# Attention output projection: 32 tiles written out in place of a loop, weights loaded in the stage before, two copies a tile removed

## The chip, the cores and the metric

The kernel runs on one core of one Trainium2 chip (trn2). The metric is the device time of one launch in microseconds. The kernel before took 1389.25 us as the median of three runs (1389.2 to 1391.12). All arrays are float32 unless said otherwise.

## The reference, cut to what matters

The program is a two-layer network on 4096 tokens of 256 features: a state-space mixer, a mixture of 16 experts with 4 chosen, an attention over 512-token sequences with a sparse pattern, and a second mixture of 16 experts with 2 chosen. Each of the four adds its input and is followed by a layer norm without gain. The change lies in the third, in its last lines and in the first lines of the fourth:

```python
out = out.transpose(0, 2, 1, 3).reshape(Bsz, t_len, d)      # attention, 4096 x 256 in all
attn = out @ Wo.T + bo
x = _layernorm(x + attn, axis=-1)                           # the tiles called xo, or x3
logits = x_flat @ Wr + br                                   # 16 logits a token, bias added later
# second experts: h = x_flat @ W1[e] + b1[e]; layernorm; gelu; @ W2[e] + b2[e]
```

## The kernel before, in words

The program is a chain of stages, and in each every engine has its own list of instructions inside an `nc.Block()`. All engines meet at a barrier at a block's end. Inside, they are ordered by semaphores alone. `attend` (L1706) computes the attention and leaves its result `o` in the left half of the buffer `qk` (`o` = `qk[:, :, 0:256]`). The right half receives the residual `x2b` by one DMA late in `attend`. `attend_out` (L2101) is the stage of the change. The dispatch of the second experts follows it.

`attend_out` takes 32 tiles of 128 tokens by 256 features (`BL` = 32). For tile t:

- ScalarE copies `o[t]` to `oc` (L2216).
- TensorE transposes `oc` in two halves into `pT` (L2180), ScalarE copies that to `oT` (L2222), and TensorE multiplies `oT` by the projection `ao_w` into `pO` (L2187).
- GpSimd adds the bias to the residual, `xb` = `x2b[t]` + `ao_bias` (L2162).
- VectorE adds: `res` = `pO` + `xb` (L2253), takes the statistics `st` (L2255), the mean and variance `mv` (L2257), and adds epsilon, `var` (L2258). GpSimd raises it to the power -1/2, `rs` (L2157). VectorE normalizes to `xo` (L2266).
- TensorE transposes `xo` into `pX` (L2194), ScalarE copies that to `xT` (L2227), TensorE forms the 16 logits in `pG` (L2201), and ScalarE copies them out (L2235). ScalarE also copies `xo` to `x3`, which is the buffer `x` (L2229).
- The sync engine SP stores `xo` to device memory (L2142). Once a tile it also issues one 256 KB load of the second experts' weights (L2139, by the names `R<-in_W`).

The order on each engine is that of `steps` (L433). It writes out the first tiles and the last, and between them puts a hardware loop (`eng.Fori`, L441) whose body holds two steps. Inside the loop, addresses and semaphore targets are computed in registers. `hold` (L60) puts a semaphore increment of its own in front of an instruction. All tile buffers are rings of two. `Chain` (L35) makes VectorE wait for its own preceding instruction, which `res` to `st`, `st` to `mv` and `mv` to `var` need. In one step, VectorE does `res(t)`, `st`, `mv`, `var`, then `xo(t-1)`. A later `res(t)` waits for the `xo` that stands just in front of it (`dve.wait_ge(xo_done, t + 1)`, two counts being given ahead).

The stage begins with the load of `ao_w` and `ao_bias` (L2130, L2131). TensorE and GpSimd wait for both.

Of the kernel before, what the change touches and what calls it, by code (L numbers as in the profile page):

```python
# [15 lines left out]
P = 128  # L16
# [1689 lines left out]
def attend(nc, T, W):  # L1706
    with ExitStack() as ctx:
# [83 lines left out]
        with ExitStack() as pctx, nc.Block() as block:  # L1791
# [309 lines left out]
def attend_out(nc, T, W):  # L2101
    with ExitStack() as ctx:
# [6 lines left out]
        oT = [sb(f"oT{i}", [P, KD, P]) for i in range(2)]  # L2109
        rs_ = [sb(f"res{i}", [P, D]) for i in range(2)]  # L2110
        xo = [sb(f"xo{i}", [P, D]) for i in range(2)]
        xT = [sb(f"xT{i}", [P, KD, P]) for i in range(2)]
        st = [sb(f"st{i}", [P, 6]) for i in range(2)]
        mv = [sb(f"mv{i}", [P, 2]) for i in range(2)]
        var = [sb(f"var{i}", [P, 1]) for i in range(2)]
        rs = [sb(f"rs{i}", [P, 1]) for i in range(2)]
        o, x2b, x3, ident = T["o"], T["x2b"], T["x1"], T["ident"]
        x2_in, w_in = T["x2_in"], S("w_in")
        oc_done, oT_full, oT_done, y_full, res_done, own_sem = (S("oc"), S("oT_full"), S("oT"), S("y_full"), S("res"), S("own"))
        var_done, rs_done, xo_done, xT_full, xT_done, g_full, lg_done = (S("var"), S("rs"), S("xo"), S("xT_full"),  # L2120
                                                                       S("xT"), S("g_full"), S("lg"))
        xb_done, x3_done, stored = S("xb"), S("x3"), [S(f"stored{i}") for i in range(2)]

        with ExitStack() as pctx, nc.Block() as block:
# [3 lines left out]
            @block.sync  # L2128
            def _(sp):
                sp.dma_start(w[:, :, :], W["woT"].rearrange("(k p) n -> p k n", p=P)).then_inc(w_in, 16)  # L2130
                sp.dma_start(bias[:, :], W["bo"].partition_broadcast(P)).then_inc(w_in, 16)  # L2131
                sp.wait_ge(w_in, 32)
                for i in range(2):
                    sp.sem_inc(stored[i], 16)

                def body(s, h, q, on):

                    for dst, src in (((T["w1"], W["W1"]), (T["w2b"], W["W2"]))[q],):
                        sp.dma_start(dst[:, bass.ds(h, 1), :, :], src.rearrange("e (k p) n -> p e k n", p=P)[:, bass.ds(h, 1), :, :]  # L2139
                                     ).then_inc(T["w1_in"], 16)  # L2140
                    sp.wait_ge(xo_done, s + 3)
                    sp.dma_start(T["x3_d"].rearrange("(p i) d -> p i d", i=BL)[:, bass.ds(s, 1), 0:D]  # L2142
                                 .rearrange("p i d -> p (i d)"), xo[q][:, :]).then_inc(stored[q], 16)
                steps(sp, BL, 0, 2, body)
                for i in range(2):
                    sp.wait_ge(stored[i], 16 * (BL // 2 + 1))

            @block.gpsimd
            def _(pool):
                pool.wait_ge(x2_in, 16)  # L2150
                pool.wait_ge(w_in, 32)

                def body(s, h, q, on):
                    if on(3):
                        t, r = s - 3, (q - 3) % 2
                        pool.wait_ge(var_done, t + 1)
                        pool.tensor_tensor(rs[r][:, :], var[r][:, :], T["half"][:, 0:1], ALU.pow).then_inc(rs_done, 1)  # L2157
                    if on(0):

                        pool.wait_ge(res_done, s + 1)  # L2160
                        hold(pool, T)
                        pool.tensor_tensor(xb[q][:, :], x2b[:, bass.ds(s, 1), :].rearrange("p a d -> p (a d)"),  # L2162
                                           bias[:, :], ALU.add).then_inc(xb_done, 1)
                steps(pool, BL, 3, 2, body)

            @block.tensor
            def _(pe):
                pe.sem_inc(oT_full, 2)
                pe.sem_inc(y_full, 2)
                pe.sem_inc(xT_full, 2)  # L2170
                pe.sem_inc(g_full, 2)
                pe.wait_ge(w_in, 32)

                def body(s, h, q, on):
                    if on(1):
                        t, r = s - 1, (q - 1) % 2
                        pe.wait_ge(oc_done, t + 1)
                        pe.wait_ge(oT_done, t + 1)
                        for k in range(KD):
                            mm = pe.transpose(pT[r][:, k * P:(k + 1) * P], oc[r][:, k * P:(k + 1) * P], ident[:, :])  # L2180
                        mm.then_inc(oT_full, 1)
                    if on(2):
# [3 lines left out]
                        for k in range(KD):  # L2186
                            mm = pe.matmul(pO[r][:, 0:D], oT[r][:, k, :], w[:, k, :], start=k == 0, stop=k == KD - 1)  # L2187
# [530 lines left out]
```

## Time and profile before

| | us |
|---|---|
| median of 3 runs (lowest, highest) | 1389.25 (1389.2, 1391.12) |
| the profiled execution's own time | 1391.19 |
| its span | 1389.4 |
| last instruction of the attention on VectorE ends | 980.9 |
| first issue of this stage (SP, L2130) | 981.42 |
| first issue of the next block (SP, L2674) | 1058.61 |

The span is the time between the first and last instruction of the profiled execution, and what lies around it is 1.8 us. The profiled execution was slower than the median of the runs by 1.9 us. The stage takes 77.2 us of the span. VectorE (DVE in the rows), TensorE (PE), ScalarE (ACT) and GpSimd (POOL) each have a row for busy time in the page. PEld is TensorE's weight load, which overlaps with its matmuls. A float32 matmul stands as two records, so the four records of `pO` for one tile are two matmuls.

### The profile page before, as it was taken

To read this page: it belongs to the slowest core of one execution; us is meant where nothing else is said; L and a number is where in the kernel's file an instruction comes from. 1 tells how busy PE (TensorE), PEld (TensorE's weight loads), DVE (VectorE), ACT (ScalarE), POOL (GpSimd) and SP (SyncE) were. 2 spreads that over 40 slices of the span, in tenths; PEclk is the share of its full clock that TensorE was granted. 3 is DMA by queue.
4 is the path that set the end of the run, shared out by engine and by line. 5 is a ranking of instruction groups with operands and counts; after the bars stand their busy time and mean duration, and the time that the engine had idled before them with its cause. 6 is when DMAs were issued, how large, how long until landed. Compare 5 with 4: busy or idle time off the path is not lost. (4 is left out here: it accounts for less than half of the span.)

```text
span 1389.4 us, 22716 instructions
## 1 busy us (share of the span) xinstructions
PE 1127.7 (81%) x4693; PEld 734.5 (53%) x4693; DVE 901.6 (65%) x2712; ACT 567.9 (41%) x1424; POOL 577.1 (42%) x581
## 2 busy tenths in 40 slices
PE   6999946986889999997798879948594489999910
PEld 2443325984568888875443335423473267777700
DVE  4666654746934444442788886667677777777737
ACT  3554535523635555543233320001362346555623
POOL 0000002111065555552777749028362147777623
PEclk9999977987889999998999999979796599999965
DMA  6000012129045555565444423220364123333363
GB/s 200 1 0 0 0 37 87 63 66 316 4 131 159 158 161 158 160 145 198 146 133 133 133 90 46 54 85 0 99 186 154 33 69 107 107 103 105 93 239 149
DMA packets 111127, 149.65 MB, mean 108 GB/s; under 512 B 37327, under 2 KB 90927, under 8 KB 110143
## 3 DMA queue, kind: packets, MB, share of 16 engines
q1 hardware_dynamic: 90306, 90.13, 20.0%
q0 software_dynamic: 20736, 58.49, 15.8%
q8 instruction: 41, 0.67, 0.2%
q14 instruction: 44, 0.36, 0.1%
HBM read 100.49 MB, written 48.08 MB: 107 GB/s over the span
## 5 line engine op out<-in xcount | busy, mean ns | idle before, releaser
L761 POOL DMA_INDIRECT e_xg<-x_d,slot_tok x144 | 136.7, 949 | 134.0 <-DVE e_wcol L859 96.1
L798 PE MATMUL e_pH<-R,e_xT 128*128 x576 | 153.6, 390 | 2.1 <-DVE e_xT L854 1.6
L1361 POOL DMA_INDIRECT R<-y_d,slot_of x128 | 126.6, 989 | 60.7 <-issue 38.1
L2309 POOL DMA_INDIRECT e_xg<-x_d,slot_tok x80 | 77.6, 970 | 72.6 <-SPq L2299 34.4
L798 PEld LDWEIGHTS e_pH<-R,e_xT 128*128 128x128 f32 x576 | 99.2, 192 | 15.9 <-issue 6.9
L864 DVE TENSOR_TENSOR e_hh<-e_sg,e_pH 128x128 f32<-128x128 f32 x144 | 41.5, 288 | 88.5 <-ACT e_sg L828 87.4
L854 DVE COPY e_xT<-e_pX 128x256 f32<-128x256 f32 x144 | 61.1, 424 | 50.0 <-PE e_pX L788 31.5
L838 ACT ACTIVATE e_yo<-e_pY,e_wcol 128x256 f32<-128x256 f32 x144 | 68.4, 475 | 58.6 <-DMA y_d<-e_yo 40.8
L2314 POOL DMA_INDIRECT y_d<-e_yo,slot_dst x80 | 79.4, 993 | 30.0 <-issue 21.3
L427 POOL TENSOR_TENSOR mx_y_rs<-mx_y_var,half 128x32 f32<-128x32 f32 x1 | 5.4, 5434 | 205.1 <-DVE mx_y_var L418 205.1
L2342 PE MATMUL e_pH<-R,e_xT 128*128 x320 | 87.1, 396 | 4.3 <-DVE e_hb L2451 3.0
L2359 PE MATMUL e_pY<-R,e_hT 128*128 x320 | 90.5, 405 | 0.0
L811 PE MATMUL e_pY<-R,e_hT 128*128 x288 | 86.9, 384 | 0.0
L238 PE MATMUL mx_pA<-x,mx_w_in 128*128 x128 | 60.0, 624 | 14.8 <-ACT mx_work L306 8.1
L2378 ACT ACTIVATE e_xT<-e_pX 128x256 f32<-128x256 f32 x80 | 30.7, 384 | 95.5 <-PE e_pX L2334 95.5
L828 ACT ACTIVATE e_sg<-e_pH 128x128 f32<-128x128 f32 x144 | 39.9, 277 | 73.1 <-PE e_pH L798 72.3
L2387 ACT ACTIVATE e_hT<-e_pHT,be,g 128x128 f32<-128x128 f32 x160 | 64.8, 454 | 5.8 <-issue 3.0
L1545 PE MATMUL c_pQ<-w_qkv,c_lhs 128*128 128x512 f32 x128 | 65.3, 633 | 0.6 <-ACT c_lhs L1583 0.6
L2342 PEld LDWEIGHTS e_pH<-R,e_xT 128*128 128x128 f32 x320 | 56.6, 197 | 11.9 <-issue 6.4
L1896 POOL TENSOR_TENSOR R<-w_qkv,x 128x256 f32<-128x256 f32 (+1 forms) x20 | 36.0, 1839 | 62.4 <-DVEq L2074 62.4
L788 PE MATMUL e_pX<-ident_sb,e_xg 128*128 128x128 f32 x288 | 56.1, 277 | 6.6 <-DMA e_xg<-x_d,slot_tok 6.2
L2359 PEld LDWEIGHTS e_pY<-R,e_hT 128*128 128x128 f32 x320 | 54.2, 189 | 13.7
(375 smaller groups left out, 2652.7 us busy)
## 6 DMA issues: line engine op xcount, KB each, us to landing
y_d<-e_yo SPq DMA_DIRECT2D x144, 128.0 KB
R<-in_W SPq DMA_DIRECT2D x32, 256.0 KB
R<-y_d SPq DMA_DIRECT2D x16, 512.0 KB, 11.1
x<-in_x SPq DMA_DIRECT2D x1, 4096.0 KB, 14.3
x_d<-mx_work SPq DMA_DIRECT2D x8, 512.0 KB, 3.0
x<-x_d SPq DMA_DIRECT2D x8, 512.0 KB, 8.2
R<-in_w13T SPq DMA_DIRECT2D x1, 4096.0 KB, 17.0
R<-in_rope SPq DMA_DIRECT2D x4, 1024.0 KB, 11.5
```

The source lines that it names most:

```text
L761: pool.indirect_dma_start(xg[t % 8][:, :], None, T["x1_d"], bass.IndirectOffsetOnAxis(ap=T["slot_tok"][:, t:t + 1], axis=0)).then_inc(x_in ...
L798: mm = pe.matmul(pH[r][:, 0:D], xT[r][:, k, :], w, start=k == 0, stop=k == KD - 1)
L811: pe.matmul(pY[r][:, 0:D], hT[r][:, :], w, start=True, stop=True).then_inc(y_full, 1)
L838: act.activation(yo[r][:, :], pY[r][:, 0:D], ACT.Identity, scale=wcol[(q - 3) % 8][:, :]).then_inc(y_done, 1)
L854: dve.tensor_copy(xT[r][:, :, :].rearrange("p k n -> p (k n)"), pX[r][:, 0:D]).then_inc(xT_done, 1)
L1361: pool.indirect_dma_start(yg[t % RING][:, k * D:(k + 1) * D], None, T["y_d"], bass.IndirectOffsetOnAxis(ap=T["slot_of"][:, t, k:k + 1], ax ...
L1545: mm = pe.matmul(pQ[u % 2][:, :], lhs[u % 2][:, k, :], w[:, k, 0:2 * D], start=False, stop=k == KD - 1)
L2309: pool.indirect_dma_start(xg[s % 8][:, :], None, T["x3_d"], bass.IndirectOffsetOnAxis(ap=T["slot_tok"][:, s:s + 1], axis=0)).then_inc(x_in ...
L2314: pool.indirect_dma_start(T["y_d"], bass.IndirectOffsetOnAxis(ap=T["slot_dst"][:, t:t + 1], axis=0), yo[t % YO][:, :], None).then_inc(y_st ...
L2342: mm = pe.matmul(pH[r][:, 0:D], xT[r][:, k, :], row(w1[:, :, k, :], e), start=k == 0, stop=k == KD - 1)
L2359: mm = pe.matmul(pY[r][:, 0:D], hT[r][:, k, :], row(w2[:, :, k, :], e), start=False, stop=k == KD - 1)
L2387: ins = act.activation(hT[r][:, k, :], pHT[r][:, k * P:(k + 1) * P], ACT.Gelu, scale=g1[:, k, bass.ds(e, 1)], bias=be1[:, k, bass.ds(e, 1)])
```

## The change

1. The two loads of `Wo` and `bo` are issued in `attend`, after the three count tables and in front of SP's wait for `far_done`. They go to the buffers `w13s` and `w2s`, which the first expert layer's shared expert has done with. A new semaphore `wo_in` tells of them. `attend_out` no longer issues them.
2. All 32 tiles are written out on all five engines, with addresses and semaphore targets as constants. There is no loop, no register arithmetic and no `hold`.
3. TensorE transposes directly from `o` (which lies in `qk`), so `oc` is gone. VectorE writes the normalized tile directly to `x3`, so `xo` and ScalarE's copy of it are gone. SP stores from `x3`. The semaphore of the normalized tile is still `xo_done`.
4. `xb` and `res` are rings of four, and `mv`, `var` and `rs` have one column for each tile. `res(t)` waits for `xo(t-4)` instead of the one just in front. The normalizing instruction waits for `rs_done` alone; its waits for the old store, `xT_full` and `x3_done` are gone.
5. TensorE's transpose of the normalized tile comes at step t+5 (before, t+4), its logits at t+6 (before, t+5). GpSimd adds `xb` in front of the power in each step.

```diff
@@ attend, block.sync @@
+                sp.dma_start(T["w13s"][:, :, :], W["woT"].rearrange("(k p) n -> p k n", p=P)).then_inc(T["wo_in"], 16)
+                sp.dma_start(T["w2s"][:, :], W["bo"].partition_broadcast(P)).then_inc(T["wo_in"], 16)
                 sp.wait_ge(far_done, 6)
@@ attend_out @@
-        w = sb("w", [P, KD, D])
-        bias = sb("bias", [P, D])
-        xb = [sb(f"xb{i}", [P, D]) for i in range(2)]
-        oc = [sb(f"oc{i}", [P, D]) for i in range(2)]
-        rs_ = [sb(f"res{i}", [P, D]) for i in range(2)]
-        xo = [sb(f"xo{i}", [P, D]) for i in range(2)]
+        w, bias = T["w13s"], T["w2s"]
+        xb, res = ([sb(f"{nm}{i}", [P, D]) for i in range(RING)] for nm in ("xb", "res"))
...
@@ block.sync @@
-                sp.dma_start(w[:, :, :], W["woT"].rearrange("(k p) n -> p k n", p=P)).then_inc(w_in, 16)
-                sp.dma_start(bias[:, :], W["bo"].partition_broadcast(P)).then_inc(w_in, 16)
...
-                steps(sp, BL, 0, 2, body)
+                for t in range(BL):
+                    dst, src = ((T["w1"], W["W1"]), (T["w2b"], W["W2"]))[t % 2]
+                    sp.dma_start(dst[:, t // 2, :, :], src.rearrange("e (k p) n -> p e k n", p=P)[:, t // 2, :, :]).then_inc(T["w1_in"], 16)
+                    sp.wait_ge(xo_done, t + 1)
+                    sp.dma_start(T["x3_d"].rearrange("(p i) d -> p i d", i=BL)[:, t, 0:D], x3[:, t, :]).then_inc(stored, 16)
+                sp.wait_ge(stored, 16 * BL)
@@ block.gpsimd @@
-                steps(pool, BL, 3, 2, body)
+                for s in range(BL + 2):
+                    if s < BL:
+                        if s >= RING:
+                            pool.wait_ge(res_done, s - RING + 1)
+                        pool.tensor_tensor(xb[s % RING][:, :], x2b[:, s, :], bias[:, :], ALU.add).then_inc(xb_done, 1)
+                    if s >= 2:
+                        t = s - 2
                         pool.wait_ge(var_done, t + 1)
+                        pool.tensor_tensor(rs[:, t:t + 1], var[:, t:t + 1], T["half"][:, 0:1], ALU.pow).then_inc(rs_done, 1)
@@ block.tensor @@
-                    if on(1):
-                        t, r = s - 1, (q - 1) % 2
-                        pe.wait_ge(oc_done, t + 1)
-                        pe.wait_ge(oT_done, t + 1)
...
-                steps(pe, BL, 5, 2, body)
+                pe.wait_ge(T["wo_in"], 32)
+                for s in range(BL + 6):
+                    if s < BL:
+                        if s >= 2:
+                            pe.wait_ge(oT_done, s - 1)
+                        for k in range(KD):
+                            mm = pe.transpose(pT[s % 2][:, k * P:(k + 1) * P], o[:, s, k * P:(k + 1) * P], ident[:, :])
+                        mm.then_inc(oT_full, 1)
+                    if 0 <= s - 1 < BL:
+                        t = s - 1
                         pe.wait_ge(oT_done, t + 1)
+                        if t >= 2:
+                            pe.wait_ge(res_done, t - 1)
                         for k in range(KD):
+                            mm = pe.matmul(pO[t % 2][:, 0:D], oT[t % 2][:, k, :], w[:, k, :], start=k == 0, stop=k == KD - 1)
+                        mm.then_inc(y_full, 1)
+                    if 0 <= s - 5 < BL:
+                        t = s - 5
+                        pe.wait_ge(xo_done, t + 1)
...
+                    if 0 <= s - 6 < BL:
+                        t = s - 6
                         pe.wait_ge(xT_done, t + 1)
...
@@ block.scalar @@
-                        hold(act, T)
-                        act.activation(oc[q][:, :], o[:, bass.ds(s, 1), :].rearrange("p a d -> p (a d)"),
-                                       ACT.Identity).then_inc(oc_done, 1)
...
-                        act.activation(x3[:, bass.ds(t, 1), :].rearrange("p a d -> p (a d)"), xo[r][:, :],
-                                       ACT.Identity).then_inc(x3_done, 1)
...
@@ block.vector @@
-                        dve.wait_ge(xo_done, t + 1)
-                        dve.tensor_tensor(rs_[r][:, :], pO[r][:, 0:D], xb[r][:, :], ALU.add).then_inc(res_done, 1)
...
-                        hold(dve, T)
...
-                        dve.wait_ge(stored[r], (h + (q - 3) // 2 + 1) * 16)
-                        dve.wait_ge(xT_full, t + 1)
-                        dve.wait_ge(x3_done, t + 1)
-                steps(dve, BL, 5, 2, body)
+                own = Chain(dve, own_sem)
+                for s in range(BL + 4):
+                    if 0 <= s - 3 < BL:
+                        t = s - 3
+                        dve.wait_ge(rs_done, t + 1)
+                        dve.tensor_scalar(x3[:, t, :], res[t % RING][:, :], mv[:, t, 0:1], rs[:, t:t + 1],
+                                          ALU.subtract, ALU.mult).then_inc(xo_done, 1)
+                    if 0 <= s - 1 < BL:
+                        t = s - 1
+                        dve.wait_ge(y_full, t + 1)
                         dve.wait_ge(xb_done, t + 1)
+                        if t >= RING:
+                            dve.wait_ge(xo_done, t - RING + 1)
+                        dve.tensor_tensor(res[t % RING][:, :], pO[t % 2][:, 0:D], xb[t % RING][:, :], ALU.add).then_inc(res_done, 1)
+                        dve.wait_ge(res_done, t + 1)
+                        own.step(dve.bn_stats(st[t % 2][:, :], res[t % RING][:, :]))
+                        own.step(dve.bn_aggr(mv[:, t, :], st[t % 2][:, :]))
+                        dve.tensor_scalar(var[:, t:t + 1], mv[:, t, 1:2], EPS, None, ALU.add).then_inc(var_done, 1)
```


TensorE, in this stage (`ao_` is its prefix, the number behind a name its buffer). One round of the loop before, with the turn of the loop:

```order
L2180 MATMUL ao_pT0<-ident_sb,ao_oc0 128x128 x2
L2184 REGISTER_ALU
L2187 MATMUL ao_pO1<-ao_w,ao_oT1 128x256 x2
L2194 MATMUL ao_pX1<-ident_sb,ao_xo1 128x128 x2
L2201 MATMUL ao_pG0<-w_route,ao_xT0 128x16 x2
L441 REGISTER_ALU
L441 COMPARE_AND_BRANCH
```

And now, two of the written steps:

```order
L2153 MATMUL ao_pT1<-ident_sb,qk 128x128 x2
L2161 MATMUL ao_pO0<-w13s,ao_oT0 128x256 x2
L2169 MATMUL ao_pX0<-ident_sb,x 128x128 x2
L2177 MATMUL ao_pG1<-w_route,ao_xT1 128x16 x2
L2153 MATMUL ao_pT0<-ident_sb,qk 128x128 x2
L2161 MATMUL ao_pO1<-w13s,ao_oT1 128x256 x2
```

The matmuls and their order within a step are the same. Their sources are `qk` and `x` instead of `ao_oc` and `ao_xo`, and the register rows and the branch are gone.

VectorE, in this stage. One round of the loop before, with its turn:

```order
L2253 TENSOR_TENSOR ao_res1<-ao_pO1,ao_xb1 128x256
L2255 BN_STATS ao_st1<-ao_res1 128x6
L50 ISA
L2257 BN_AGGR ao_mv1<-ao_st1 128x2
L50 REGISTER_ALU
L2258 TENSOR_SCALAR ao_var1<-ao_mv1 128x1
L2263 REGISTER_ALU
L2266 TENSOR_SCALAR ao_xo0<-ao_res0,ao_mv0,ao_rs0 128x256
L441 REGISTER_ALU
L441 COMPARE_AND_BRANCH
```

And now:

```order
L2217 TENSOR_TENSOR ao_res3<-ao_pO1,ao_xb3 128x256
L2219 BN_STATS ao_st1<-ao_res3 128x6
L2220 BN_AGGR ao_mv<-ao_st1 128x2
L2221 TENSOR_SCALAR ao_var<-ao_mv 128x1
L2209 TENSOR_SCALAR x<-ao_res2,ao_mv,ao_rs 128x256
L2217 TENSOR_TENSOR ao_res0<-ao_pO0,ao_xb0 128x256
```

The five instructions of a tile stand in the order of before. The last of them reads `ao_res2` while the next writes `ao_res0`; before, a ring of two made these the same buffer.

SP, in the stage before (`attend`), as it stands now:

```order
L1800 DMA w_qkv<-in_cnt 128x1280
L1800 DMA w_qkv<-in_cntc 128x448
L1800 DMA at_cntf<-in_cntf 64x124
L1801 DMA w13s<-in_woT 128x2x256
L1802 DMA w2s<-in_bo 128x256
L1804 DMA far_d<-R 128x1536
```

The two loads at L1801 and L1802 stood at the head of the changed stage before.

## Rows read from the trace of the kernel before

**Rows 1.** Start of the stage, timeline: start us, us, engine, line, operation, [idle before <-releaser]

```profile
981.80 0.72 ACT L2216 ACTIVATE ao_oc<-qk 128x256 f32<-128x256 f32 x2 [11.43 <-PEq L2168]
984.88 1.12 PE L2180 MATMUL ao_pT<-ident_sb,ao_oc 128*128 128x128 f32 x4 [16.71 <-DMA ao_bias<-in_bo]
988.15 0.42 DVE L2253 TENSOR_TENSOR ao_res<-ao_pO,ao_xb 128x256 f32<-128x256 f32 x1 [7.23 <-PE ao_pO L2187]
```

**Rows 2.** Windows: stretch, length, busy (x) by engine, PEclk, DMA share, GB/s

```profile
985.00:989.00 4.00, 3.95 (x12) 3.00 (x13) 0.81 (x2) 1.69 (x6) 1.64 (x3) 0.50 0.23 66
989.00:995.00 6.00, 4.68 (x27) 3.56 (x27) 4.46 (x16) 2.59 (x9) 4.00 (x7) 0.96 0.21 65
1010.00:1025.00 15.00, 14.33 (x87) 10.74 (x85) 11.66 (x37) 10.07 (x37) 9.41 (x16) 1.00 0.62 186
```

**Rows 3.** Line L2253 (ao_res), once a tile: durations, first and last start

```profile
L2253 DVE TENSOR_TENSOR ao_res<-ao_pO,ao_xb x32: 423/425/426, 988.2 to 1052.1; 128x256 f32<-128x256 f32 x32
```

**Rows 4.** VectorE timeline, the second tile and one whole round ahead of the loop

```profile
989.97 0.42 DVE L2253 TENSOR_TENSOR ao_res<-ao_pO,ao_xb 128x256 f32<-128x256 f32 x1 [0.42 <-PE ao_pO L2187]
...
991.96 0.42 DVE L2253 TENSOR_TENSOR ao_res<-ao_pO,ao_xb 128x256 f32<-128x256 f32 x1
992.41 0.43 DVE L2255 BATCH_NORM_STATS2 ao_st<-ao_res 128x6 f32<-128x256 f32 x1
992.99 0.18 DVE L2257 BATCH_NORM_AGGREGATE ao_mv<-ao_st 128x2 f32<-128x6 f32 x1
993.20 0.15 DVE L2258 TENSOR_SCALAR ao_var<-ao_mv 128x1 f32<-128x1 f32 x1
993.39 0.41 DVE L2266 TENSOR_SCALAR ao_xo<-ao_res,ao_mv,ao_rs 128x256 f32<-128x256 f32 x1
993.93 0.42 DVE L2253 TENSOR_TENSOR ao_res<-ao_pO,ao_xb 128x256 f32<-128x256 f32 x1
```

**Rows 5.** TensorE timeline, one round of the loop

```profile
1043.90 0.44 PE L2194 MATMUL ao_pX<-ident_sb,ao_xo 128*128 128x128 f32 x2 [0.15 <-DVE ao_xo L2266]
1044.18 0.52 PE L2201 MATMUL ao_pG<-w_route,ao_xT 128*128 128x16 f32 x4
1044.59 0.41 PE L2180 MATMUL ao_pT<-ident_sb,ao_oc 128*128 128x128 f32 x2
1044.83 1.09 PE L2187 MATMUL ao_pO<-ao_w,ao_oT 128*128 128x256 f32 x4
```

**Rows 6.** VectorE timeline elsewhere: two stretches of the first combine, one of the last

```profile
818.01 0.42 DVE L1446 TENSOR_TENSOR c_pair<-c_pair 128x256 f32<-128x256 f32 x1
818.35 0.41 DVE L1449 SCALAR_TENSOR_TENSOR R<-c_pQ,R 128x256 f32<-128x256 f32 x1
...
820.48 0.15 DVE L1471 TENSOR_SCALAR c_var<-c_mv 128x1 f32<-128x1 f32 x1
820.55 0.68 DVE L1440 TENSOR_TENSOR R<-c_pQ,R 128x512 f32<-128x512 f32 x1
...
1342.45 0.43 DVE L2507 BATCH_NORM_STATS2 c_st<-x 128x6 f32<-128x256 f32 x1
1342.91 0.18 DVE L2509 BATCH_NORM_AGGREGATE c_mv<-c_st 128x2 f32<-128x6 f32 x1
```

**Rows 7.** TensorE timeline in the second experts, four matmuls 256 wide and what follows

```profile
1200.09 1.03 PE L2342 MATMUL e_pH<-R,e_xT 128*128 x4
1200.95 0.38 PE L2350 MATMUL e_pHT<-ident_sb,e_hn 128*128 128x128 f32 x2
```

**Rows 8.** End of the stage, timeline: the last ao_xo, and the next block's first issue

```profile
1054.27 0.41 DVE L2266 TENSOR_SCALAR ao_xo<-ao_res,ao_mv,ao_rs 128x256 f32<-128x256 f32 x1 [0.29 <-DMA x_d<-ao_xo]
...
1058.61 0.34 SPq L2674 DMA_DIRECT2D b<-in_b  x1
```

**Rows 9.** Waits of the SP queue from 815 to 1060: total us, times, longest

```profile
SPq L1802 <- POOL R L1878: 11.1, 1, 11.1
```

**Rows 10.** Waits in the second experts, 1110 to 1330: total us, times, longest

```profile
PEld e_pH L2342 <- issue: 6.4, 9, 1.8
```

More of the change, by code:

```diff
@@ L2101, in attend_out @@
 def attend_out(nc, T, W):
+    RING = 4
     with ExitStack() as ctx:
@@ L2148, in _ @@
+                sp.wait_ge(stored, 16 * BL)
             @block.gpsimd
             def _(pool):
[L2150 to L2155, printed above, removed]
-                        pool.wait_ge(var_done, t + 1)
[L2157 to L2163, printed above, removed]
@@ L2192, in body @@
+                    if 0 <= s - 6 < BL:
+                        t = s - 6
                         pe.wait_ge(xT_done, t + 1)
+                        if t >= 2:
+                            pe.wait_ge(lg_done, t - 1)
                         for k in range(KD):
-                            mm = pe.transpose(pX[r][:, k * P:(k + 1) * P], xo[r][:, k * P:(k + 1) * P], ident[:, :])
-                        mm.then_inc(xT_full, 1)
-                    if on(5):
-                        t, r = s - 5, (q - 5) % 2
-                        pe.wait_ge(xT_done, t + 3)
-                        pe.wait_ge(lg_done, t + 1)
-                        for k in range(KD):
-                            mm = pe.matmul(pG[r][:, 0:E_], xT[r][:, k, :], T["w_route"][:, k, :], start=k == 0, stop=k == KD - 1)
+                            mm = pe.matmul(pG[t % 2][:, 0:E_], xT[t % 2][:, k, :], T["w_route"][:, k, :], start=k == 0, stop=k == KD - 1)
@@ L2237, in _ @@
-                steps(act, BL, 6, 2, body)
-                act.wait_ge(lg_done, BL + 2)
-                act.wait_ge(x3_done, BL + 2)
+                for s in range(BL + 7):
+                    if s < BL:
+                        act.wait_ge(oT_full, s + 1)
+                        if s >= 2:
+                            act.wait_ge(y_full, s - 1)
+                        act.activation(oT[s % 2][:, :, :].rearrange("p k n -> p (k n)"), pT[s % 2][:, 0:D],
+                                       ACT.Identity).then_inc(oT_done, 1)
+                    if 0 <= s - 5 < BL:
+                        t = s - 5
+                        act.wait_ge(xT_full, t + 1)
+                        if t >= 2:
+                            act.wait_ge(g_full, t - 1)
+                        act.activation(xT[t % 2][:, :, :].rearrange("p k n -> p (k n)"), pX[t % 2][:, 0:D],
+                                       ACT.Identity).then_inc(xT_done, 1)
+                    if 0 <= s - 7 < BL:
+                        t = s - 7
+                        act.wait_ge(g_full, t + 1)
+                        act.activation(T["logits"][:, t, :], pG[t % 2][:, 0:E_], ACT.Identity).then_inc(lg_done, 1)
@@ L2241, in _ @@
+                act.wait_ge(lg_done, BL)
             @block.vector
             def _(dve):
[L2243 to L2267 removed]
```

91 lines of the change are left out of this document (12 added, 79 removed).

## The prediction

> **What bounds the stage now.** I read the timeline at the start of the stage first, then the windows of the stage, then the timelines of the two busiest engines for one tile, and last the end of the stage. Other stages matter only as sources of durations.
>
> The start: ScalarE works at 981.80, released by TensorE's sequencer, so TensorE's list was running then. TensorE itself starts at 984.88, and the row names the load of `ao_bias` as what ended the wait [rows 1]. The first `res` starts at 988.15. In between, TensorE was granted 0.50 of its clock, 1.2 GHz, and from 989 on nearly 2.4 GHz [rows 2].
>
> The rate: `res` runs once a tile, 32 times, from 988.2 to 1052.1 [rows 3]. The second one starts at 989.97 [rows 4]. That leaves 30 periods in 62.1 us, 2.07 us each. Two engines fill such a period almost wholly.
> - VectorE: the round that starts at 991.96 takes 1.97 us without a loop [rows 4]. Its steps, start to start, are `res` to `st` 0.45, `st` to `mv` 0.58, `mv` to `var` 0.21, `var` to `xo` 0.19, and `xo` to the next `res` 0.54.
> - TensorE: the round at 1043.90 has `pX` to `pG` 0.28, `pG` to `pT` 0.41, `pT` to `pO` 0.24, and `pO` busy to 1045.92 [rows 5]. The sum is 2.02 us, and it started with a wait for `xo`.
>
> So each waits for the other in turn: `pX` for `xo`, and `res` for `pO`. No other engine is near: in a window of 15 us ScalarE is busy 10.07, GpSimd 9.41, and the DMA engines 0.62 [rows 2].
>
> **The change part by part.**
>
> *Weights in `attend`.* The two loads are queued on SP behind the three tables and ahead of the store of `far`, for which SP waited 11.1 us on GpSimd [rows 9]. Two more issues fit in that wait, so they cost nothing. Without that cover each would delay the far scores by its issue time, some 0.4 us. The destination is free and its last reader in the first experts is long past. In the stage TensorE can begin when its list begins: 984.88 - 981.80 = **3.1 us earlier**. GpSimd's `xb` starts earlier as well. Its 0.7 us are hidden behind the first transposes. What is late next is the slow clock. The 3.27 us from the first transpose to the first `res` stay, as does the 1.82 us from the first to the second `res` [rows 1, 4], since TensorE will again have been idle and will start at half clock. If it were not, that would be a gain; I give it none.
>
> *VectorE's period.* Nothing is removed from its five instructions. The gaps change.
> - `st` to `mv`: `hold` goes. In the last combine the same pair, with the same wait on its own result but no `hold`, takes 0.46 us [rows 6], against 0.58.
> - `xo` to `res`: the wait for the instruction just in front becomes one for `xo` four tiles ago. In the first combine two instructions of the same length without such a wait start 0.34 us apart [rows 6]. If nothing is gained it is 0.54.
> - `var` to `xo`: four waits become one. A short instruction followed by an unrelated one shows 0.07 [rows 6]. If nothing is gained it is 0.19.
>
> The lower bound is 0.45 + 0.46 + 0.21 + 0.07 + 0.34 = 1.53 us, the upper 1.97. These rows show a next instruction starting before the reported end of the one in front, where it does not wait on it. The Trainium skill says otherwise in VectorE: DVE Perf Modes, section The DRAIN you can't avoid: the next operation can't start until the pipe is empty, and a semaphore after each operation costs nothing extra. By that rule `xo` to `res` would stay 0.54 and `var` to `xo` 0.19, and the sum would be 1.85 us or more. The trace bears out the shorter gap. I take 1.55.
>
> *TensorE's period.* The twelve records of a tile stay. What goes is the wait ahead of `pX`: it now stands three `pO` behind what `xo(t)` needs. The last step, `pO` to `pX` without a wait, is not shown in this stage. In the second experts four such records are followed by the next group 0.86 us after their start [rows 7]. So the period is 0.28 + 0.41 + 0.24 + 0.86 = 1.79, taken as **1.80 us**. The lower bound is 1.48: in the window of 15 us its weight loads are busy 10.74 us [rows 2], or 0.716 x 2.07 a tile, and they follow one another. The upper bound is 2.02, the round of now. I take 1.80, since each of its four gaps is one that the engine showed with nothing missing. TensorE then is the slower of the two, at 1.80 against 1.55, and sets the rate. `res(t)` waits for `pO(t)`, and `pO(t)` only for `res(t-2)`, which is long done.
>
> Thirty periods: 30 x (2.07 - 1.80) = **8.1 us**. VectorE's lower bound, 1.53, is above TensorE's, so the bounds of the stage are 1.53 and 2.0: 16.2 and 2.1 us.
>
> *ScalarE.* Two copies of 0.4 us a tile go. Its instructions stand beside the others' work, and neither `res` nor `pX` waited for it [rows 4, 5]; this alone is worth nothing. If it stayed, it would still fit in 1.80 us.
>
> *The end.* The last `xo` waited 0.29 us for an old store [rows 8]; that goes. From its start to the next block's first issue it is 4.3 us, a chain of transpose, copy, logits and the last store. It loses at most some waiting in line. I take **0.4 us** for both, with bounds 0 and 0.9.
>
> *SP.* It issues the same two transfers a tile. 384 KB a tile in 1.80 us instead of 2.07 is 218 GB/s instead of about 186-190. At a share of 0.62 for 186 [rows 2] that would be 0.73, and nothing in the stage but the last store waits for a landing. Cost nothing.
>
> *After the stage.* All of it moves by the same amount; the weights of the second experts are issued before the stage ends, as now.
>
> The sum: 3.1 + 8.1 + 0.4 = 11.6 us. The profiled execution goes from 1391.2 to 1379.6 us, its span from 1389.4 to 1377.8. The median of the runs was 1.9 us below the profiled one, and it goes from 1389.25 to **1377.7 us**.
>
> **The rivals.**
>
> *VectorE keeps the bound.* If waits that are satisfied cost what the waits of now cost, its period stays between 1.85 and 1.97. That gives 30 x 0.10 to 0.22 = 3.0 to 6.6 us, with 3.5 us for start and end: 1379.2 to 1382.8 us. For it speaks that `xo` to `res` has been 0.54 or 0.55 in each round, whatever TensorE did, and that three semaphores still stand ahead of `res`. Against it are the pairs of the first combine. By the Trainium skill's rule on the pipe (above) it would be this one, at 1379.2.
>
> *The transfers set the rate.* If 186 GB/s were the ceiling, the 32 x 393 KB = 12.6 MB would take 67.6 us from the first issue at 981.5 to 1049.1. With the wait for the last store the next block would start near 1049.7, 8.9 us earlier than now: 1380.4 us. Against it: the share is 0.62.
>
> *Slower than before: instruction supply.* 26 tiles that were turns of a loop are now read once each on five engines. In the second experts, also written out, TensorE's waits that the profile can't name reach 1.8 us [rows 10]. If such a stall came in this stage whenever an engine crosses into a new piece of its list, and each moved the path, eight of them (14.4 us) would turn the gain of 11.6 into a loss of 2.8 us, which is the 0.2% that a measurement of this kernel can tell from no change. With ten of them, 18 - 11.6 = 6.4 us slower: 1395.7 us. Against it: those waits came 9 times in 220 us with 6.4 us in total, and two engines that stall at different times partly cover each other.
>
> *The change doesn't do what it says.* The start could stay where it is, if something else holds TensorE until 984.9. Then 3.1 us are missing: 1380.8 us. Against it: ScalarE was released at 981.80 by TensorE's own list.
>
> **How the numbers follow.** The forecast, TensorE at 1.75 to 1.88 us a tile, has 0.5; its own range is 1376 to 1380 us. VectorE's bound has 0.27, the transfers 0.05, the late start 0.05, a period below 1.75 has 0.08, and stalls of the instruction supply 0.05, of which 0.03 end above 1392. The range of 1374.5 to 1383.0 us reaches from a period of 1.70 to VectorE at 1.97, and leaves out less than 2 in 10. Faster by over 0.2% (below 1386.5) is 0.94, within 0.2% 0.03, slower 0.03.
>
> **What would show it.** In the changed profile: the first transpose near 981.8 and the first `res` near 985.1; `res` 31 times about 1.80 us apart with VectorE idle 0.2 us and more before it, released by `pO`; TensorE without a wait ahead of `pX`; `xo` to `res` possible in 0.34 us; the next block's first issue near 1047.0. The prediction is wrong if `res` starts 1.9 us apart without waiting for `pO`, if TensorE's clock is granted at 0.50 beyond the first tiles, or if unnamed waits of a microsecond stand on TensorE or VectorE.

## The result and the profile after

| | before | changed |
|---|---|---|
| median, us | 1389.22 (4 runs) | 1373.97 (4 runs, 1369.24 to 1376.83) |
| the profiled execution's own time | 1391.19 | 1373.46 |
| its span | 1389.4 | 1371.6 |
| first issue of the stage on SP | 981.42 | 979.90 |
| first issue of the next block | 1058.61 | 1040.68 |
| stage, between the two | 77.19 | 60.78 |
| from there to the end of the span | 330.79 | 330.92 |

The ratio of the changed kernel to the one before is 0.9884, with a 95% interval of 0.9867 to 0.9900. That is 16.1 us of 1389.2 (13.9 to 18.5). The stage alone is 16.4 us shorter in the profile. What follows it is unchanged. The 1.5 us ahead of it are not the change's: in all kernels below the first issue of the stage lies between 975.3 and 987.3 us, and the same changed kernel profiled a second time had it at 982.1. The stage is therefore the better ruler.

The timeline of the changed kernel at the start (start us, us, engine, line, operation, idle before and its releaser), to be set beside [rows 1]:

```profile
978.65 0.76 DVE L2099 TENSOR_TENSOR qk<-qk,at_fb 128x256 f32<-128x256 f32 x2
...
979.96 1.09 PE L2153 MATMUL ao_pT<-ident_sb,qk 128*128 128x128 f32 x4 [13.29 <-PEq L1791]
...
983.20 0.42 DVE L2217 TENSOR_TENSOR ao_res<-ao_pO,ao_xb 128x256 f32<-128x256 f32 x1 [3.79 <-PE ao_pO L2161]
```

The first transpose now begins 0.55 us after the attention's last instruction (979.41), where it began 3.96 us after it (980.92 and 984.88). Its row names TensorE's own sequencer at the end of the block of `attend` (L1791), no longer a load. To the first `res` it is 3.24 us, as before.

The windows (stretch, length, busy by engine in the order PE, PEld, DVE, ACT, POOL, then PEclk, DMA share, GB/s), against [rows 2]:

```profile
980.00:984.00 4.00, 3.95 (x12) 3.00 (x13) 0.76 (x2) 1.14 (x3) 2.09 (x3) 0.50 0.21 66
984.00:988.00 4.00, 4.00 (x22) 3.36 (x21) 3.11 (x13) 1.16 (x4) 2.63 (x4) 0.91 0.09 30
...
1005.00:1020.00 15.00, 15.00 (x108) 13.73 (x107) 13.26 (x45) 7.55 (x27) 11.93 (x18) 1.00 0.82 244
```

The clock again starts at 0.50. In the middle of the stage TensorE is busy 15.00 of 15 us, where it was 14.33, and its weight loads fill 13.73 of them, where they filled 10.74. The transfers run at 244 GB/s, so 186 was no ceiling. The full 15.00 does not by itself say that TensorE sets the rate: `ring2_hold` below shows it too, and there VectorE is the slower one.

The line of `res`, against [rows 3], and one round of VectorE near the front of the stage, against [rows 4]:

```profile
L2217 DVE TENSOR_TENSOR ao_res<-ao_pO,ao_xb x32: 415/424/426, 983.2 to 1033.9; 128x256 f32<-128x256 f32 x32
```

```profile
989.68 0.42 DVE L2217 TENSOR_TENSOR ao_res<-ao_pO,ao_xb 128x256 f32<-128x256 f32 x1
...
990.13 0.43 DVE L2219 BATCH_NORM_STATS2 ao_st<-ao_res 128x6 f32<-128x256 f32 x1
...
990.59 0.18 DVE L2220 BATCH_NORM_AGGREGATE ao_mv<-ao_st 128x2 f32<-128x6 f32 x1
...
990.80 0.15 DVE L2221 TENSOR_SCALAR ao_var<-ao_mv 128x1 f32<-128x1 f32 x1
990.88 0.40 DVE L2209 TENSOR_SCALAR x<-ao_res,ao_mv,ao_rs 128x256 f32<-128x256 f32 x1
...
991.20 0.42 DVE L2217 TENSOR_TENSOR ao_res<-ao_pO,ao_xb 128x256 f32<-128x256 f32 x1
```

Start to start the gaps are 0.45, 0.46, 0.21, 0.08 and 0.32: a round of 1.52 us. The 31 periods between the `res` are 1.91, then eleven of 1.52 or 1.53, one of 1.64, seventeen of 1.70 or 1.71, and a last one of 1.54. All 30 after the first take 48.84 us, where they took 62.16.

A round of TensorE where the period is 1.70, against [rows 5]:

```profile
1005.56 0.41 PE L2153 MATMUL ao_pT<-ident_sb,qk 128*128 128x128 f32 x2
...
1005.81 1.03 PE L2161 MATMUL ao_pO<-w13s,ao_oT 128*128 128x256 f32 x4
...
1006.47 0.36 PEld L2169 LDWEIGHTS ao_pX<-ident_sb,x 128*128 128x128 f32 x2
...
1006.68 0.38 PE L2169 MATMUL ao_pX<-ident_sb,x 128*128 128x128 f32 x2
...
1006.90 0.52 PE L2177 MATMUL ao_pG<-w_route,ao_xT 128*128 128x16 f32 x4
...
1007.26 0.42 PE L2153 MATMUL ao_pT<-ident_sb,qk 128*128 128x128 f32 x2
```

The gaps are 0.25, 0.87, 0.22 and 0.36 us. The weights of `pX` are loaded at 1006.47, while `pO` is still multiplying. In the kernel before, that load could start only when `xo` was there.

VectorE in the same round:

```profile
1006.39 0.40 DVE L2209 TENSOR_SCALAR x<-ao_res,ao_mv,ao_rs 128x256 f32<-128x256 f32 x1
...
1006.88 0.42 DVE L2217 TENSOR_TENSOR ao_res<-ao_pO,ao_xb 128x256 f32<-128x256 f32 x1
```

`pO` ends at 1006.84 and `res` starts at 1006.88. That is 0.49 us after the instruction in front, where near the front of the stage it is 0.32. So TensorE sets the rate here.

The end of the stage, against [rows 8] and the last logits of the kernel before, which the first line shows:

```profile
1057.74 0.18 ACT L2235 ACTIVATE logits<-ao_pG 128x16 f32<-128x16 f32 x1 [0.99 <-PE ao_pG L2201]
```

```profile
1036.44 0.50 SPq L2128 DMA_DIRECT2D x_d<-x  x1
...
1038.38 0.18 ACT L2199 ACTIVATE logits<-ao_pG 128x16 f32<-128x16 f32 x1 [0.69 <-PE ao_pG L2177]
1040.68 0.33 SPq L2623 DMA_DIRECT2D b<-in_b  x1
```

and the waits of the SP queue in it (total us, times, longest):

```profile
SPq L2118 <- DMA x_d<-x: 3.3, 1, 3.3
```

The last compute instruction ends at 1038.56, and the stage then still waits for its last store, which was issued at 1036.44 and took 0.50 + 3.3 us. From the last `res` to the end of the last logits it is 4.61 us, where it was 5.79 (1052.13 to 1057.92). From there to the next block it is 2.12 us, where it was 0.69.

### The profile page after: what moved, and what is told of

It reads as the page before. It is cut to its first block and busy times, and to the rows that moved or that the text cites. A ratio compares the mean times of both kernels' runs of the same rounds, so it can differ in the third digit from the quotient of the medians.

```text
span 1371.6 us, 21710 instructions
## 1 busy us (share of the span) xinstructions
PE 1115.9 (81%) x4693; PEld 733.7 (53%) x4693; DVE 905.9 (66%) x2712; ACT 550.5 (40%) x1360; POOL 569.8 (42%) x581
## 5 line engine op out<-in xcount | busy, mean ns | idle before, releaser
L238 PE MATMUL mx_pA<-x,mx_w_in 128*128 x128 | 60.6, 629 | 13.9 <-DMA x<-in_xT 7.0
L1848 PE MATMUL at_bank<-R,ident_sb 128*128 128x256 f32 x128 | 55.8, 610 | 8.9 <-DVE R L1909 6.4
```

## The experiments

Each was profiled, and timed against the kernel before. Times below are read from the timelines, in microseconds. Columns: from the stage's first issue to the first transpose, from there to the first `res`, from the first to the second, the 30 periods after it, from the last `res` to the next block's first issue, and their sum, the stage.

| kernel | to pT | to res 1 | res 1-2 | 30 periods | end | stage | ratio to before (95%) |
|---|---|---|---|---|---|---|---|
| before | 3.46 | 3.27 | 1.82 | 62.16 | 6.48 | 77.19 | |
| early_only | 0.49 | 3.24 | 1.37 | 62.09 | 6.47 | 73.66 | 0.9958 (0.9944 to 0.9973) |
| written_only | 3.83 | 3.27 | 1.98 | 59.88 | 6.94 | 75.90 | 0.9976 (0.9956 to 0.9996) |
| changed | 0.06 | 3.24 | 1.91 | 48.84 | 6.73 | 60.78 | 0.9884 (0.9867 to 0.9900) |
| after_again | 0.06 | 3.24 | 2.06 | 48.84 | 8.06 | 62.26 | 0.9878 (0.9854 to 0.9902) |
| lag3 | 0.06 | 3.24 | 1.77 | 53.84 | 6.02 | 64.93 | 0.9934 (0.9915 to 0.9953) |
| lag7 | 0.05 | 3.25 | 1.85 | 48.47 | 6.61 | 60.23 | 0.9892 (0.9865 to 0.9918) |
| ring2 | 0.05 | 3.25 | 1.97 | 52.72 | 7.18 | 65.17 | 0.9899 (0.9868 to 0.9930) |
| hold_back | 0.05 | 3.24 | 2.01 | 49.16 | 7.22 | 61.68 | 0.9877 (0.9848 to 0.9906) |
| ring2_hold | 0.05 | 3.24 | 2.06 | 55.75 | 6.13 | 67.23 | 0.9925 (0.9907 to 0.9943) |
| copies_back | 0.60 | 3.24 | 1.61 | 48.89 | 10.03 | 64.37 | 0.9895 (0.9878 to 0.9912) |
| w_ahead | 0.05 | 3.24 | 1.80 | 48.83 | 6.03 | 59.95 | 0.9860 (0.9844 to 0.9877) |
| warm_ahead | 0.05 | 2.94 | 1.88 | 48.84 | 5.45 | 59.16 | 0.9868 (0.9851 to 0.9884) |
| best | 0.06 | 2.05 | 1.21 | 48.84 | 5.04 | 57.20 | 0.9852 (0.9823 to 0.9881) |

The intervals of the ratios are some 4 to 9 us wide, so they can't tell neighbours apart. The 30 periods can: `changed`, `after_again`, `w_ahead`, `warm_ahead` and `best`, which don't differ there, agree within 0.01 us.

### One part of the change alone

`early_only` is the kernel before, with this in `attend`, and `attend_out` reading from there:

```diff
+                sp.dma_start(T["w13s"][:, :, :], W["woT"].rearrange("(k p) n -> p k n", p=P)).then_inc(T["wo_in"], 16)
+                sp.dma_start(T["w2s"][:, :], W["bo"].partition_broadcast(P)).then_inc(T["wo_in"], 16)
                 sp.wait_ge(far_done, 6)
```

> The kernel before, with only the two loads of Wo and bo moved into the attention. Theory A (three separate gains: the start, the round of TensorE, the lead at the front): TensorE's first transpose comes 0.5 us after the attention's last instruction on VectorE instead of 4.0, the period of res stays 2.07 us, the stage (first issue of it to first issue of the next block) is 73.8 us instead of 77.2, so 3.4 us. Rival (the first tiles are bound by something else): first res not more than 1 us earlier, time unchanged.

The first transpose came 1.39 us after the attention's last instruction (976.30 and 977.69) and not 0.5, since it still waits for ScalarE's copy to `oc`. So that stretch gives 2.97 us. Another 0.45 us came between the first and the second `res` (1.37 instead of 1.82), which the expectation had not counted. The stage is 3.5 us shorter and its middle unchanged. The start is a term of its own. That its size came out as expected is in part luck.

`written_only` is the kernel before with its loops written out:

```diff
-                steps(dve, BL, 5, 2, body)
+                written_out(BL, 5, 2, body)
```

(the same on the other four engines).

> The kernel before, with the five hardware loops of the stage written out and nothing else changed: rings of two, the copies, hold and the late weights stay. Theory A: the loop itself cost 0.08 to 0.10 us a tile; the period of res falls from 2.07 to 1.97-1.99, the round that VectorE showed ahead of the loop, and the stage shrinks by 2.5 to 3 us. Rival (the loop and its registers were the whole of it): the period falls to 1.70 and the stage by 11 us.

The 30 periods took 59.88 us instead of 62.16: nearly all are 1.97 to 1.99, the round that VectorE showed ahead of the loop [rows 4], and two are 2.34 and 2.17. The loops were 2.3 us, not the whole. The stage is only 1.3 us shorter, not 2.5 to 3, as its start, its second `res` and its end took 1.0 us more in this profile. TensorE's gap `pG` to `pT` fell with them:

```profile
1020.33 0.52 PE L2201 MATMUL ao_pG<-w_route,ao_xT 128*128 128x16 f32 x4
...
1020.70 0.42 PE L2180 MATMUL ao_pT<-ident_sb,ao_oc 128*128 128x128 f32 x2
```

It is 0.37 us here, against 0.41 in the loop [rows 5].

### The place of pX

`lag3` is the changed kernel with `pX` two steps earlier:

```diff
-                    if 0 <= s - 5 < BL:
-                        t = s - 5
+                    if 0 <= s - 3 < BL:
+                        t = s - 3
                         pe.wait_ge(xo_done, t + 1)
```

(the same for what follows it on TensorE and ScalarE).

> The changed kernel, with the transpose pX of the normalized tile two steps earlier (step t+3 instead of t+5), logits too. It then stands behind pO(t+2), as in the kernel before. Theory A: TensorE waits for xo ahead of each pX, can't load weights ahead, and xo -> pX -> pG -> pT -> pO -> res closes a ring: period 1.80 to 1.95 us, with the gap pX to pG 0.28 and pG to pT 0.41 as in the kernel before; the stage is 5 to 8 us longer than the changed kernel's 60.8. Rival (the distance is worth nothing, since TensorE is the slower engine anyway): period 1.70, stage within 1 us of 60.8.

Periods alternate between 1.70 and 1.92, and the 30 take 53.84 us, or 1.79 each. That is at the lower edge of what was expected; the stage is 4.2 us longer, not 5 to 8, because its end is 0.7 us shorter. A long round of TensorE:

```profile
1013.17 0.20 PEld L2169 LDWEIGHTS ao_pX<-ident_sb,x 128*128 128x128 f32 x2 [0.40 <-DVE x L2209]
1013.17 0.44 PE L2169 MATMUL ao_pX<-ident_sb,x 128*128 128x128 f32 x2
...
1013.44 0.52 PE L2177 MATMUL ao_pG<-w_route,ao_xT 128*128 128x16 f32 x4
...
1013.81 0.41 PE L2153 MATMUL ao_pT<-ident_sb,qk 128*128 128x128 f32 x2
```

The weight load waits 0.40 us for the normalized tile, starts together with its matmul, and `pX` to `pG` is 0.27 again. In rounds without the wait it is 0.22. So 0.28 in [rows 5] contained a weight load that nothing covered. `pG` to `pT` is 0.37 here too, not the 0.41 expected: the wait for `xo` does not lengthen that gap, the loop did.

`lag7` moves `pX` two steps later than the changed kernel.

> The changed kernel, with pX and the logits two steps later still (t+7, t+8). Theory A: TensorE's fast first steps (no pX, no pG) give it a lead that the ring of two pO caps, and VectorE runs at its own 1.52 us until the lead is used up; two more such steps: 13 or 14 periods of 1.52 at the front instead of 11, the rest 1.70, and two more steps to drain at the end (0.6 us each on TensorE, partly hidden behind VectorE's last tiles): stage within 0.7 us of 60.8. Rival (the fast front is something else, for example the DMA load of the first tiles): still 11 periods of 1.52.

Thirteen periods of 1.52 now stand at the front instead of eleven, so the 30 take 0.37 us less. TensorE's first steps have no `pX` and no `pG`. They put it ahead of VectorE, as far as the ring of two `pO` allows, and VectorE runs at its own 1.52 until that lead is used up at 0.18 us a tile. In `lag7` two such steps end in a wait for `res`, so the two further light steps add no lead, but the lead is used up two tiles later:

```profile
984.07 1.10 PE L2161 MATMUL ao_pO<-w13s,ao_oT 128*128 128x256 f32 x4 [0.18 <-DVE ao_res L2217]
```

### VectorE's terms

`ring2` sets `RING = 2`. `hold_back` puts the increment back. `ring2_hold` does both.

```diff
-    RING = 4
+    RING = 2
...
                         own.step(dve.bn_stats(st[t % 2][:, :], res[t % RING][:, :]))
+                        hold(dve, T)
```

> The changed kernel with rings of two instead of four, without hold. Theory A: xo to res goes from 0.34 back to 0.54 us, VectorE's round from 1.52 to 1.73, so that it is just above TensorE's 1.70: all 30 periods 1.73, 51.9 us instead of 48.8, stage 3.1 us longer. Rival (the ring is hidden behind TensorE): the first eleven periods change by less than 0.1 us, the rest 1.70, stage within 1 us.

> The changed kernel with hold back between st and mv, rings of four. Theory A: VectorE's round is 1.52 + 0.12 = 1.64 us, below TensorE's 1.70. TensorE's lead is used up at 0.06 us a tile instead of 0.18, so some 25 or all of the 30 periods are 1.64 instead of eleven of 1.52 and the rest 1.70: 49.3 to 49.6 us instead of 48.8, stage 0.5 to 0.8 us longer. Rival: 1.52 and 1.70 as before, since the rule on VectorE's pipe makes the increment free.

> The changed kernel, with rings of two instead of four and the semaphore increment of hold back between st and mv on VectorE. Theory A: VectorE's own round is 1.52 + 0.20 (xo to res 0.54 again) + 0.12 (st to mv 0.58 again) = 1.84 us, above TensorE's 1.70, so it sets the rate: stage about 30 x 1.84 - 48.8 = 6 us longer than 60.8, TensorE waiting for res. Rival (a satisfied wait costs nothing, as the rule on VectorE's pipe has it): period 1.70 and stage unchanged.

The timeline of `ring2`, and that of `hold_back`:

```profile
1002.35 0.40 DVE L2209 TENSOR_SCALAR x<-ao_res,ao_mv,ao_rs 128x256 f32<-128x256 f32 x1
1002.89 0.42 DVE L2217 TENSOR_TENSOR ao_res<-ao_pO,ao_xb 128x256 f32<-128x256 f32 x1
```

```profile
1001.05 0.43 DVE L2219 BATCH_NORM_STATS2 ao_st<-ao_res 128x6 f32<-128x256 f32 x1
1001.62 0.18 DVE L2221 BATCH_NORM_AGGREGATE ao_mv<-ao_st 128x2 f32<-128x6 f32 x1
```

A wait for the instruction just in front costs 0.54 - 0.32 = 0.22 us, and `hold` 0.57 - 0.46 = 0.11. With the ring of two every period is 1.74 or 1.75, one excepted at 2.11, and the 30 take 3.9 us more (expected 3.1). With `hold` they are about 1.63 for 26 periods, then three of 1.70 and one of 1.64, and take 0.3 us more. With both it is 1.86, and 6.9 us more. So the terms do not add by themselves: each counts only as far as it lifts VectorE above TensorE's 1.70, or eats the lead. What separates 1.86 from the 1.97 of `written_only` is `var` to `xo`, 0.07 instead of 0.18. No run changes that gap's waits alone, but `copies_back` below puts two of them back.

### The copies

`copies_back` puts both of ScalarE's copies back, `oc` two tiles ahead, rings of four, and lets the store wait for the copy to `x3`. On VectorE the normalizing instruction then waits for `x3_done` and `xT_full` of four tiles ago as well:

```diff
-                    sp.wait_ge(xo_done, t + 1)
+                    sp.wait_ge(x3_done, t + 1)
...
+                        act.activation(x3[:, t, :], xo[t % 4][:, :], ACT.Identity).then_inc(x3_done, 1)
...
+                        if t >= 4:
+                            dve.wait_ge(x3_done, t - 3)
+                            dve.wait_ge(xT_full, t - 3)
```

> The changed kernel, with both copies on ScalarE back: o to oc (a ring of four, two tiles ahead) and the normalized tile from xo (ring of four) to x3, which the store reads. Theory A: ScalarE had room (0.94 us of 1.70 busy, 1.77 with the copies is just above 1.70): period of res 1.75 to 1.85, as ScalarE becomes the slowest by a little, stage 1.5 to 5 us longer than 60.8. Rival (my prediction's: the copies stand beside the others' work and are worth nothing): period 1.70, stage within 0.5 us of 60.8.

The rival was right for the sum of the 30 periods: 48.89 us against 48.84. My 1.77 us for ScalarE added up reported durations. These overlap, and the window shows it busy (the fourth engine in the row) for 11.74 of 15 us:

```profile
1005.00:1020.00 15.00, 15.00 (x108) 13.66 (x108) 13.79 (x45) 11.74 (x46) 12.51 (x19) 1.00 0.79 235
```

So ScalarE takes 1.33 us of each 1.70, and the later periods are 1.70 as before. The periods at the front are not the same, though: four of 1.52 or 1.53, then ten of 1.57 or 1.58. The two added waits do that on VectorE, although what they wait for is four tiles old, and `var` to `xo` is 0.11 us instead of 0.07:

```profile
990.91 0.15 DVE L2236 TENSOR_SCALAR ao_var<-ao_mv 128x1 f32<-128x1 f32 x1
991.02 0.41 DVE L2224 TENSOR_SCALAR ao_xo<-ao_res,ao_mv,ao_rs 128x256 f32<-128x256 f32 x1
```

TensorE's lead then lasts longer, and the sum stays. The 3.3 us at the end are this experiment's own: its last store waits for a copy that stands several steps behind the tile, where the kernel before stored from `xo`.

### The end and the start of the stage

`w_ahead` issues the 256 KB weight loads six tiles ahead:

```diff
+                for t in range(6):
+                    weights(t)
                 for t in range(BL):
+                    if t + 6 < BL:
+                        weights(t + 6)
```

> The changed kernel, with the 32 weight loads of the second experts issued six tiles ahead, so that none is queued between the last stores. Theory A: the stage's last 2 us are the last store's landing (3.8 us after its issue, behind a 256 KB load); with nothing ahead of it, it lands in about 2 us, and the end is set by ScalarE's last logits. Last res to next block's first issue: 5.3 to 5.6 us instead of 6.73, stage 59.3 to 59.8 us instead of 60.8, the middle unchanged. Rival (the store's time is its own, or the barrier's): 6.7 us again.

The end is 6.03 us instead of 6.73 and 8.06 in the two profiles of the changed kernel. The direction is as expected, the size half of it: SP still waited 2.8 us for the last store, where about 2 were expected. `warm_ahead`, with the same order of loads, has 5.45. As two profiles of one kernel differ by 1.33 us at this place, the effect of the order of the loads alone is not settled.

`warm_ahead` adds useless work for TensorE behind its last matmul in `attend`:

```diff
+                pe.wait_ge(o_done, 8)
+                for _ in range(12):
+                    pe.matmul(bank[4][:, :], ident[:, :], pairs[0][:, 0:512], start=True, stop=True)
```

> As w_ahead, and TensorE does 12 matmuls without use (512 wide, into a bank already read) in the last 10 us of the attention, where it has nothing to do. Theory A: the first tiles are slow because the clock is granted at 0.50 after that idle stretch; with it kept busy, first transpose to first res is 2.0 us instead of 3.24, first to second res 1.52 instead of 1.91, the stage 1.6 us shorter than w_ahead: 57.7 to 58.2 us. Rival (the first tile's time is latency of the engines, not clock): 3.2 and 1.9 us again; or the useless work delays the first transpose.

It missed: 2.94 and 1.88 us instead of 2.0 and 1.52. The windows show why:

```profile
974.70:977.30 2.60, 0.01 (x1) 0.04 (x1) 1.98 (x6) 0.00 (x0) 0.00 (x0) 1.00 0.00 0
977.30:981.00 3.70, 3.44 (x12) 2.65 (x13) 0.74 (x2) 1.00 (x3) 2.09 (x3) 0.63 0.68 215
...
979.00:980.00 1.00, 1.00 (x4) 0.63 (x4) 0.00 (x0) 0.00 (x0) 0.43 (x1) 0.50 1.05 354
```

The useless work ended at 974.70, and TensorE was idle for 2.6 us with the clock still at 1.00. The clock fell to 0.50 when the tiles had begun.

`best` has 14 such matmuls, the loads ahead, and no wait for the stores at the stage's end. That wait stands at the head of the second experts on GpSimd:

```diff
-                sp.wait_ge(stored, 16 * BL)
...
+                pool.wait_ge(T["x3_out"], 16 * BL)
                 for s in range(n + LAG):
```

> The changed kernel with three additions: weight loads six tiles ahead, 14 useless matmuls at the attention's end (two more than in warm_ahead, so that TensorE's idle stretch ahead of its first transpose is below 1 us instead of 2.6), and the wait for the 32 stores moved from the stage's end to the head of the second experts on GpSimd, the first that reads what they wrote. Theory A: first transpose to first res 2.0 us instead of 3.24, first to second res 1.5 instead of 1.9 (1.6 us together, unless the clock falls in spite of the matmuls, as in warm_ahead), last res to next block's first issue 5.0 us or less instead of 6.73, as ScalarE's last logits end it. Stage 57.0 to 58.0 us against 60.8. Rival for the start: 3.2 and 1.9 again, stage 59.0.

```profile
974.00:978.00 4.00, 3.43 (x8) 1.17 (x7) 3.67 (x10) 0.00 (x0) 0.00 (x0) 1.00 0.00 0
978.00:981.00 3.00, 2.43 (x13) 2.02 (x14) 0.60 (x2) 1.04 (x3) 2.09 (x3) 1.00 0.51 160
```

With an idle stretch of 0.9 us the clock stayed at 1.00. The two added matmuls both shorten that stretch and lengthen the work in front of it, and these two were not separated. The first `res` came 2.05 us after the first transpose and the second 1.21 us later: 1.9 us gained at the front. The end is 5.04 us, and what follows the stage takes 331.0 us, where it is 330.9 with the changed kernel: the moved wait gives nothing back. The stage is 57.20 us, 3.6 and 5.1 less than in the two profiles of the changed kernel.

> The changed kernel again, unchanged: stage 60.5 to 61.0 us, the first eleven or twelve periods 1.52 us, the others 1.70, and a median 13 to 18 us below the kernel before's. The stage is fixed within 0.3 us, and what varies from run to run lies in other stages.

The changed kernel again had the same middle and a stage of 62.26 us, outside the 60.5 to 61.0 expected: its last store landed still later, and the end took 8.06 us. So the stage is not fixed within 0.3 us; its end depends on when that store lands. By medians, `best` is at 1370.08 and `after_again` at 1375.95 us, timed side by side, but their ratios' intervals (0.9823 to 0.9881 and 0.9854 to 0.9902) overlap.

## Why the prediction missed

It forecast 11.6 us in total, 1377.7 us with a range down to 1374.5. Measured were 1373.97 us, and 16.1 us by the ratio. The direction and the engines were right. The time lies below the range, because one term of the sum was sized wrongly. By the runs' times it lies only 0.5 us below, which is less than their spread; the stage shows the miss clearly, with 16.4 us against 11.6: 0.3 more at the start, 0.1 less up to the second `res`, 5.2 more in the 30 periods, 0.65 less at the end.

- *Start: 3.1 us.* Measured 3.4: from the stage's first issue to the first transpose 3.46 became 0.06. Nearly right, and `early_only` shows that it is a term by itself. The early loads give 2.97 of it. The rest comes with the removed copy to `oc`, which the prediction priced at nothing; up to the second `res` that part is gone again, with 5.10 us in `early_only` and 5.21 in the changed kernel. The added issues in `attend` cost nothing visible.
- *The slow first tiles stay.* Right: 3.24 us, and 1.91 for the next, at a granted clock of 0.50. `best` shows that it need not be so.
- *VectorE's round: 1.53 to 1.55 us.* Measured 1.52, with each gap within 0.02 us of its row.
- *TensorE's round: 1.80 us, for all 30 periods.* **This is the step that failed, twice.** First, the round is 1.70. Three of its four gaps came from a round of the loop in which `pX` had waited for `xo`, and two of them held something that the written-out round does not have: 0.28 had an uncovered weight load in it (0.22 without, by `lag3` and the changed kernel), and 0.41 the loop's register work (0.37 in `written_only` and `lag3`, 0.36 now). I called it a round with nothing missing, though its row named the wait. Second, the slower engine's round is not the rate of the whole stage when that engine starts with lighter steps. Worked out against 1.80: eleven periods of 1.52 are 3.1 us less, those of 1.64 and 1.54 are 0.4 less, and seventeen of 1.70 are 1.7 less. Together that is the 5.2 us by which the 30 periods undercut the forecast (48.8 against 54.0).
- *The copies: nothing.* Right for the sum of the 30 periods, by `copies_back`. ScalarE has 0.4 us a tile to spare even with them.
- *The end: 0.4 us less.* Wrong in sign: 0.25 more in the first profile, 1.6 more in the second. Two changes of size hide behind it. From the last `res` to the end of the last logits the chain became 1.2 us shorter (5.79 to 4.61), where I had given 0.4 and at most 0.9. But the stage then waits for the last store, and what follows the logits grew by 1.4 us (0.69 to 2.12). `best` shows that this wait was the end: without it the next block starts 0.43 us after the logits and the end is 5.04 us. I had written that nothing but the last store has a landing waited for, and priced that one at nothing. Why its landing takes 3.8 us once and longer another time stays open; the transfers' rate is a likely cause, not a shown one. SP's wait for that store is 2.3 us at 186 GB/s in the kernel before, 2.7 at 215 in `lag3` and `ring2_hold`, 3.8 at 226 in `ring2`, and 3.3 and 4.7 at 244 and 241 in the changed kernel, but no run changed the rate alone.

The rivals. VectorE as the bound did not come, except for the eleven periods at the front, and there at 1.52 and not at 1.85 or more. Its condition, that satisfied waits cost what the waits of before cost, held only in small part: two waits for something old cost 0.04 us in `copies_back`, one for the instruction just in front 0.22 in `ring2`. The transfers set no rate, only the end. Of stalls of the instruction supply the changed kernel's two profiles show none; single periods that are 0.2 to 0.4 us too long stand in `written_only` (two) and `ring2` (one). In `written_only` VectorE stands still between `st` and `mv` (0.93 us instead of 0.57) and between `var` and `xo` (0.38 instead of 0.18), where the rows name no other engine. Their cause stays open.

The Trainium skill (VectorE: DVE Perf Modes, section The DRAIN you can't avoid) has the next operation wait for the pipe to empty, and a semaphore after each operation cost nothing extra. The same paragraph adds that a next operation that is not held starts earlier, which the prediction left out. This case's trace agrees with the addition: `xo` to `res` is 0.32 us without a wait on the instruction in front, for instructions that report 0.40. It disagrees on the semaphore: with the wait on the one in front (`ring2`) it is 0.54.

## What to carry to other kernels

Price a round from rows in which the engine waited for nothing: a stall also hides work that would otherwise run ahead, such as the next weight load. Where two engines run close to each other, give each its own round and count how many tiles the lead of the slower one lasts. A ring of two between two instructions that follow each other on one engine is a wait for the instruction in front, and costs what a ring of four doesn't. Where a stage ends in a store, its landing can be the end, and the wait for it can stand at the first reader instead.

## What the runs showed of the hardware

- VectorE starts an instruction of 256 elements 0.32 us after another that reports 0.40, if it does not wait for it (`changed`), and 0.54 after it if it does (`ring2`).
- Two more waits on VectorE for things four tiles old cost 0.04 us, 0.11 instead of 0.07 (`copies_back`).
- A semaphore increment as an instruction of its own between two dependent ones on VectorE costs 0.11 us (`hold_back`: 0.57 instead of 0.46).
- TensorE loads the next group's weights while the group in front multiplies, if the data are there. That took a transpose pair from 0.27 to 0.22 us (`lag3`, rounds with the wait and without).
- After 2.6 us of idle time at a granted clock of 1.00, the clock still fell to 0.50 once TensorE was at work again (`warm_ahead`, between 979 and 980 us). After 0.9 us, with two more matmuls in front, it did not (`best`).
- The 128 KB store that ended the stage took 3.8 and 5.2 us from its issue in two profiles of the changed kernel, behind a 256 KB load, with 244 and 241 GB/s on the core in the middle of the stage.
